# A block kernel's last four tiles in two halves, and the routing logits from centred rows

## The edit

- **Groups.** Routing goes by groups of tiles instead of blocks: `GROUPS = ((0,4), (4,4), (8,4), (12,2), (14,2))`. The last block is two groups of two tiles; `stats3`, `residual3`, `inv_std3`, `norm3`, `route_a/b/c`, `positions`, `scatters` take a group.
- **Down products of the last block.** `last_downs(h, e)` makes expert e's down products for half h (two tiles). In the loop only half 0 is made for the block's experts; half 1 follows behind the loop. Two experts share a bank. All four experts' hidden activations have to be kept: expert 14's go to `kv`, expert 15's to `rot_b` and `qk`. `add_last(h, i)` adds two experts' products of two tiles (4 instructions of 128x128).
- **Logits from centred rows.** `norm3` is split: `centre3` makes (x - mean) * (1 + cb), and PE transposes that; `route_a` makes logit = PSUM * rstd + (sb @ wg), one `scalar_tensor_tensor` of 128x8 per tile in place of one copy of 128x32. `norm3`, the second pass, stands after `route_a`. sb @ wg (`shift_lg`) is made once at the beginning: two transposes (in place of two of eight filler products), one ACT copy, two small products, one DVE copy.
- **Moved.** `positions(b-4)` goes from f = 1 to the end of f = 0, `route_c(b-4)` from f = 2 to the end of f = 0 (behind `stats3`). POOL's `scatters(1)` start at f = 1. From group 2 on the h3 transposes and logits use bank 1 (`B_Q`). ACT's four `high_part` of the last weights come before group 3's copy.
- **One-hots.** One instruction per group writes bf16 `ohb`; `oh` is gone, `route_c` multiplies the first two kinds in one instruction.

The core of the diff:

```
+GROUPS = ((0, 4), (4, 4), (8, 4), (12, 2), (14, 2))
...
+        HALF_BANKS = ((7, 2), (3, 4))
...
+        def route_bank(q):
+            return B_D if q < LAST - 1 else B_Q
...
+        def hidden(e, c):
+            if e < NBLK * E1 - 2:
+                return hid[:, e % 2, c, :]
+            if e == NBLK * E1 - 2:
+                return kv[:].rearrange("p i n -> p (i n)")[:, c * W:(c + 1) * W]
+            half = (rot_b, qk)[c // 2]
...
 # POOL, in and behind the loop
+                if f == 1 and b - 4 == 1:
+                    scatters(1, (1,))
...
-                if f == 2 and live(b - 4):
-                    scatters(b - 4)
-            inv_std(2, LAST)
-            scatters(LAST - 1)
+                if f == 2 and b - 4 == 0:
+                    scatters(0)
+                if f == 2 and b - 4 == 1:
+                    scatters(1, (0,))
+            scatters(LAST - 1, (1,), 0, 3)
+            inv_std3(LAST)
+            scatters(LAST - 1, (1,), 3, 4)
+            scatters(LAST - 1, (0,), 0, 2)
+            inv_std3(LAST + 1)
+            scatters(LAST - 1, (0,), 2, 4)
             scatters(LAST)
+            scatters(LAST + 1)
...
 # DVE
+            def centre3(q):
+                t0, n = GROUPS[q]
+                dve.wait_ge(var_ready[2], q + 1)
+                for t in range(t0, t0 + n):
+                    last = v.scalar_tensor_tensor(h3[:, t, :], x_sb[:, t, :], mv[2][:, t, 0:1],
+                                                  modb[:, t0 // TPB, 2, :], ALU.subtract, ALU.mult)
                 last.then_inc(h3_ready, 1)
+            def norm3(q):
+                ...
+                dve.wait_ge(h3T_ps, q + 1)
+                for t in range(t0, t0 + n):
+                    step(v.scalar_tensor_tensor(h3[:, t, :], h3[:, t, :], rstd[2][:, t:t + 1],
+                                                modb[:, t0 // TPB, 1, :], ALU.mult, ALU.add))
+            def route_a(q):
+                ...
-                step(v.tensor_copy(lg[:], ps[:, B_D, 0:BT * E2].rearrange("p (t e) -> p t e", t=BT)))
+                for j in range(n):
+                    step(v.scalar_tensor_tensor(lg[:, j, :], ps[:, route_bank(q), j * E2:(j + 1) * E2],
+                                                rstd[2][:, t0 + j:t0 + j + 1], shift_lg[:, t0 // TPB, :],
+                                                ALU.mult, ALU.add))
...
             route_b(LAST - 1)
-            add_expert(NBLK * E1 - 2)
-            add_expert(NBLK * E1 - 1)
+            route_c(LAST - 1)
+            add_last(0, 1)
             residual3(LAST)
-            stats(2, LAST, tiles(x_sb, LAST))
-            route_c(LAST - 1)
+            stats3(LAST)
+            centre3(LAST)
+            add_last(1, 0)
+            route_a(LAST)
+            add_last(1, 1)
+            residual3(LAST + 1)
+            stats3(LAST + 1)
+            centre3(LAST + 1)
             norm3(LAST)
-            route_a(LAST)
             route_b(LAST)
             route_c(LAST)
+            route_a(LAST + 1)
+            norm3(LAST + 1)
+            route_b(LAST + 1)
+            route_c(LAST + 1)
...
 # PE
+                    if LAST * E1 <= k < NBLK * E1:
+                        last_downs(0, k)
...
-                        warm(8, B_DN)
+                        shift_transposes()
+                        warm(6, B_DN)
...
-            downs(1)
+            E0 = LAST * E1
+            last_downs(0, E0 + 3)
             positions(LAST - 1)
-            transposes(B_D, tiles(h3, LAST), h3_ready, NBLK, h3T_ps, h3T_ready)
+            last_downs(1, E0)
+            last_downs(1, E0 + 1)
+            h3_transposes(LAST)
+            last_downs(1, E0 + 2)
             route_logits(LAST)
+            last_downs(1, E0 + 3)
             positions(LAST)
+            h3_transposes(LAST + 1)
+            route_logits(LAST + 1)
+            positions(LAST + 1)
```

More of the change, by code:

```diff
@@ L944, in residual3 @@
+            def residual3(q):
+                t, n = GROUPS[q]
+                a_, ga = acc[:, t % BT:t % BT + n], modb[:, t // TPB, 0, None, :].broadcast_to([P, n, D])
+                step(v.tensor_tensor(a_, a_, ga, ALU.mult))
                 after()
-                step(v.tensor_tensor(tiles(x_sb, blk), acc[:], tiles(x_sb, blk), ALU.add))
+                step(v.tensor_tensor(group(x_sb, q), a_, group(x_sb, q), ALU.add))
                 after()
[L948 to L955, removed]
-                after()
[L957 to L960, removed]
-                last.then_inc(h3_ready, 1)
@@ L963, in bc, with stats3 @@
[L963 to L968 removed]
+            def stats3(q):
+                n = GROUPS[q][1]
+                if q >= 1:
+                    dve.wait_ge(var_ready[2], q)
+                for j in range(n):
+                    step(v.bn_stats(st[:, j, :], group(x_sb, q)[:, j, :]))
+                after()
+                for j in range(n):
+                    last = v.bn_aggr(group(mv[2], q)[:, j, :], st[:, j, :])
+                last.then_inc(var_ready[2], 1)
@@ L976, in route_a @@
+                v.tensor_tensor(gt_[:, 0:n], top[:, 0:n, 1], top[:, 0:n, 0], ALU.subtract).then_inc(route_shift, 1)
                 after()
-                step(v.tensor_copy(ex[:], topi[:, :, 0:2].rearrange("p t k -> p k t")))
+                step(v.tensor_copy(ex[:, :, 0:n], topi[:, 0:n, 0:2].rearrange("p t k -> p k t")))
                 after()
[L979 to L983, removed]
+                o = group(ohb, q)
@@ L989, in route_a, with route_b @@
[L989 to L995, removed]
+                dve.wait_ge(onehot_ready, q + 1)
+                if q < NG - 1:
+                    v.tensor_tensor(before[:, q + 1, :], before[:, q, :], chose[:], ALU.add).then_inc(before_ready, 1)
+            def route_b(q):
+                n = GROUPS[q][1]
+                tail = group(h3r, q)
+                v.tensor_copy(tail[:, :, D], group(c_sb[:, C_TOK:C_TOK + TILES], q))
@@ new lines, in shift_transposes, with shift_logits @@
+            def shift_transposes():
+                pe.wait_ge(modb_ready, 1)
+                claim(B_D, shiftT_ready, 1)
+                for b in range(BATCH):
+                    last = m.transpose(ps[:, B_D, b * P:(b + 1) * P], modb[:, b, 1, :], ident)
+                last.then_inc(shiftT_ps, 1)
+            def shift_logits():
+                pe.wait_ge(shiftT_ready, 1)
+                claim(B_D, shift_ready, 1)
+                for b in range(BATCH):
+                    last = mm(ps[:, B_D, b * E2:(b + 1) * E2], h3T[:, b * P:(b + 1) * P], s_sb[:, S_WG:S_WG + E2])
+                last.then_inc(shift_ps, 1)
@@ L1359, in positions @@
-                last = mm(o, ones, before[:, blk, :], start=False)
-                last.then_inc(pos_ps, 1)
+                for t in range(t0, t0 + n):
+                    mm(o, ones, ohb[:, t, :], start=(t == t0), stop=False)
+                mm(o, ones, before[:, q, :], start=False).then_inc(pos_ps, 1)
             def warm(products, bank=B_M):
```

256 lines of the change are left out of this document (169 added, 87 removed).

## The program it belongs to

```
x = x + ga * attn_ref(h, ...)                 # prefix attention, then 4 dense experts (gw, silu)
h = layernorm(x) * (1 + cb) + sb              # h3 in the kernel
logits = h @ wg                               # 8 experts
idx1, idx2 = first and second largest;  g1, g2 = their gates, normalised to sum 1
loc1 = running count of first choices per expert
loc2 = running count of second choices + all first choices of that expert
disp[idx*C + loc] += h    (rows beyond the capacity are dropped)
eo = gelu(disp @ w_gate) @ w_down             # per expert
x = x + gb * (g1 * eo[first] + g2 * eo[second])
```

## The kernel as it stood

| what | value |
|---|---|
| median of 3 runs | 355.49 us (354.25 to 357.48) |
| the profiled execution's own time | 355.77 us |
| its span (first to last instruction) | 353.9 us |
| mean granted TensorE clock | 0.931 of full speed |
| busy: PE, DVE, ACT, POOL | 280.7, 224.2, 148.0, 124.1 us |
| chain that ended last, by engine | PE 55%, DVE 17%, ACT 8%, DMA 6%, POOL 6%, issue 6% |

### Its profile

The page is one execution under the profiler, slowest core; times in us unless marked ns, Lnnn a source line. Parts: engine busy times, 40 slices in busy tenths (PEclk is TensorE's granted clock), DMA queues, the critical chain, the costliest instruction groups (busy, mean ns, idle before and its releaser), DMA issues.

```text
span 353.9 us, 5120 instructions
## 1 busy us (share of the span) xinstructions
PE 280.7 (79%) x1713; PEld 220.9 (62%) x1713; DVE 224.2 (63%) x710; ACT 148.0 (42%) x280; POOL 124.1 (35%) x145
## 2 busy tenths in 40 slices
PE   0797777857799899899899989999242899999900
PEld 0454454435667587667787869879231689999900
DVE  1267999959779888599854854564751356545305
ACT  3444451458634448144453664444030264533200
POOL 3102291193100130413002344407477705646730
PEclk9989999998899999999999999999855799999965
DMA  7995003000300000000000001001011232221137
GB/s 215 398 387 233 3 1 119 2 0 0 119 2 0 0 3 1 2 1 0 2 0 2 1 27 36 3 1 47 15 54 54 80 89 70 75 66 38 52 126 260
DMA packets 14985, 22.88 MB, mean 65 GB/s; under 512 B 1904, under 2 KB 10224, under 8 KB 14320
## 3 DMA queue, kind: packets, MB, share of 16 engines
q1 hardware_dynamic: 12336, 17.26, 14.4%
q0 software_dynamic: 2048, 4.25, 3.6%
q10 hardware_dynamic: 576, 1.05, 0.8%
HBM read 13.02 MB, written 9.54 MB: 64 GB/s over the span
## 4 chain that ended last, share of the span: by engine, by line
PE 55%; DVE 17%; ACT 8%; DMA 6%; issue 6%; POOL 6%; SPq 1%; POOLq 0%; DVEq 0%; ACTq 0%
PE ps L1195 51%; DVE qp L846 2%; DMA wide<-chosen 2%; DMA proj_sb<-in_proj 2%; DVE nd L858 2%; POOL line L395 2%; PE ps L1216 2%; DVE acc L935 2%; DVE kv L837 1%; DVE st L719 1%; POOL rstd L361 1%; ACT hid L579 1%; DVE phi L819 1%; DMA phi<-line 1%; POOL phi L392 1%
## 5 line engine op out<-in xcount | busy, mean ns | idle before, releaser
L1195 PE MATMUL ps<-w_sb,hid 128*128 128x128 f32 x512 | 59.9, 276 | 0.7 <-DVE acc L935 0.7
L1195 PEld LDWEIGHTS ps<-w_sb,hid 128*128 128x128 f32 x512 | 58.7, 192 | 1.9 <-DVE acc L935 0.9
L579 ACT ACTIVATE hid<-ps,s_sb 128x512 f32<-128x512 f32 x64 | 43.3, 686 | 27.1 <-PE ps L1195 26.5
L395 POOL DMA_INDIRECT line<-h3r,dest_i x32 | 31.2, 975 | 25.7 <-DVE dest_i L1031 17.2
L1195 PE MATMUL ps<-kv,c_sb 128*128 128x512 f32 (+1 forms) x96 | 37.4, 498 | 2.2 <-DVE qp L846 2.2
L1195 PE MATMUL ps<-h2h,w1h 128*128 128x512 f32 x80 | 36.7, 459 | 0.5 <-ACT hid L579 0.3
L1195 PE MATMUL ps<-h2l,w1h 128*128 128x512 f32 x80 | 32.4, 405 | 0.0
L1195 PE MATMUL ps<-h2h,w1l 128*128 128x512 f32 x80 | 32.3, 403 | 0.0
L1195 PEld LDWEIGHTS ps<-wd_sb,hid 128*128 128x128 f32 x256 | 29.7, 192 | 0.8 <-ACT hid L273 0.2
L1195 PE MATMUL ps<-wd_sb,hid 128*128 128x128 f32 x256 | 30.0, 275 | 0.0
L846 DVE TENSOR_TENSOR qp<-ps,phi 128x1024 f32<-128x1024 f32 x16 | 19.5, 1219 | 15.0 <-PE ps L1195 15.0
(11 more groups left out here) (200 smaller groups left out, 531.1 us busy)
## 6 DMA issues: line engine op xcount, KB each, us to landing
line<-wuh SPq DMA_DIRECT2D x8, 262.0 KB, 12.5
phi<-line SPq DMA_DIRECT2D x8, 262.0 KB, 2.8
wd_sb<-in_w_down SPq DMA_DIRECT2D x1, 2048.0 KB, 12.1
chosen<-wuh SPq DMA_DIRECT2D x4, 512.0 KB, 11.2
wst<-in_w_up SPq DMA_DIRECT2D x2, 1024.0 KB, 5.0
x_sb<-in_x SPq DMA_DIRECT2D x4, 256.0 KB, 7.7
wst<-in_w SPq DMA_DIRECT2D x1, 1024.0 KB, 8.8
w_sb<-in_w SPq DMA_DIRECT2D x1, 1024.0 KB, 10.0
```

What stands on the lines that cost most here:

```text
L395: g.indirect_dma_start(out=line, out_offset=bass.IndirectOffsetOnAxis(dest_i[:, t, k:k + 1], 0), in_=h3r[:, t, :], in_offset=None).then_in ...
L579: a_.activation(hid[:, e % 2, u % FC, :], ps[:, B_UP[u % 2], :], ACT.Silu, bias=s_sb[:, c:c + 1]).then_inc(hid_ready, 1)
L1195: return m.matmul(o, l, r, start=start, stop=stop)
```

## A guess before measuring

The chain of waits from block 3's end through POOL's eight scatters to the experts' first transposes was taken as the bound. Terms -7.3 + 2.0 = -5.3 from 355.77 gave 350.5 us, range 347.8 to 354.6.

## Timing with the edit

Faster: a run takes 1.0% less time than it did.

The changed kernel takes 352.48 us (median of 4 runs, 350.84 to 353.02), the kernel before beside it 355.87 (4 runs, 354.25 to 357.48): ratio 0.9896, 95% interval 0.9857 to 0.9936, 3.4 us or 1.0% faster. Two more sets of runs of the same two kernels gave 0.9892 (0.9841 to 0.9943) and 0.9857 (0.9825 to 0.989); the three sets together are -3.4, -3.2 and -4.5 us, a mean of -3.7. The forecast was -5.3 (350.5, range 347.8 to 354.6).

What follows compares the result with a forecast made beforehand.

Steps and rivals of the forecast that it cites:

- Part 3: From the end of the down products to the last row in place: ten scatters on POOL, 7.3 us earlier.
- Part 4: Fillers before the experts: triggered later against the last row, they delay the first row transposes, a loss of 2.0 us.
- Rival 1: Fillers before the experts cost nothing, the clock being up or back at once: -7.3, 348.5 us; chance 0.10.
- Part 2: PE to the end of the down products: a hole of 1.7 before group 3's transposes, end at 252.1, 2.8 us later.
- part 1: Loop before the tail: group 0's positions and row numbers, moved to the end of f = 0, cost +0.8 us.
- Rival 3: DVE holds up POOL: ten scatters each wait up to one short instruction of 0.2, +2, 352.5 us; chance 0.08.
- Rival 5: DVE waits for PE's logits, last two tiles' variance at 257 or later: gain 3, not 7.3, 355 us; chance 0.08.
- rival 2: Clock falls at the hole before group 3's transposes, 1.85 to 4.9 us of PE work at half speed: 353.8; chance 0.15.
- the shift's transposes at the beginning: Two transposes wait for ACT with fillers queued behind: taken as 0, about 0.5 us if DVE's wait no longer covers it.
- rival 4: Clock falls at tile 0's ACT wait, block 3's second transposes and before group 3's: +8.1, 358.6 us; chance 0.07.

Runs made afterwards that it cites:

- a1: The changed kernel run once more with no edit, as the measure for others: 351.74 us, ratio 0.9857 to the kernel before.
- e4: Against the changed kernel, group 0's positions and row numbers went back to their old places: 351.35 us, ratio 0.9852.
- e9: Against the changed kernel, 14 filler products were put in the hole before group 3's transposes: 350.27 us, ratio 0.9822.
- e7: Against the changed kernel, a third half expert precedes group 3's transposes and DVE does the last two tiles' statistics before group 3's choice: 349.37 us, ratio 0.9832.
- e8: Against the changed kernel: fillers two rows earlier (20, then 40), eight fillers before the shift's transposes, last half-downs before group 3's transposes: 347.23 us, ratio 0.9739.
- e6: Against the changed kernel, group 1's positions and row numbers went back to their old places: 352.62 us, ratio 0.9924.
- e5: Against the changed kernel, h3 is normalised in both passes before PE transposes it and logits are copied from PSUM: 356.73 us, ratio 1.0036.

## Review

### Why the prediction was right, and where its size was off

The time of 352.5 us lies in the range, but the gain of 3.4 is smaller than the 5.3 of the sum; the prediction gave 0.62 to more than 1%, and the three sets gave 1.0, 0.9 and 1.3%.

**Part 3 held.** Less the 1.6 by which M is late, the variance is ready at 254.7 (forecast 254.95), the first of the ten scatters starts at 256.2 (256.15), the last at 267.7 (267.7), and T0 is 270.0 (270.0). Two misses of a quarter cancel in it: the variance is early, and from it to the first scatter it takes 1.46 (257.77 - 256.31), where 0.1 + 1.1 = 1.2 was taken. Row numbers are there at 259.43 + 0.17 and 263.90 + 0.17 for scatters that start at 260.41 and 265.53, so POOL stays the bound. T0 as it stands moved by 5.7, more than the 5 below which the prediction called itself wrong; in a1, where M is late too and the clock fell, it moved by 3.8.

**Part 4 held.** The transposes come at T0 + 5.0 in the profile. Over the nine profiles with the fillers unchanged, T0 to the third transposes is 8.8 to 10.05, mean 9.7, against 8.05 before: a loss of 0.8 to 2.0, mean 1.7. Rival 1 is out.

**Part 2 held; part 1's move was over-priced.** From group 2's logits to group 3's transposes it takes 248.83 - 239.23 = 9.6 (forecast 9.5), and the hole is 1.90 (1.7). The logits cost 0.63 where the copy cost 0.19, and the saved one-hot instructions pay it back as forecast: choice, second pass, gates and row numbers together run from 239.23 to 245.15, 5.9, where 5.96 was summed. Part 1's move costs 0.2 and not 0.8 (e4), and the half-downs end, less the 1.6 of M, at 251.6, where 252.1 was forecast.

**Rival 3 is out.** The last ten scatters start every 1.25 to 1.38, beside DVE at work and beside DVE idle (the last four: 3.79 / 3 = 1.26). By the rule of the Trainium skill's "SBUF — State Buffer", "Who interferes with whom", a DVE instruction in a two-port mode would have held them up. Apart from the first of the batch, none was late by more than 0.08 (261.67 to 263.01); whether DVE's instructions beside them were in such a mode, no run here shows. **Rival 5** is out: POOL's gap ahead of `inv_std3` ends with the variance at the forecast time.

**The term that was mis-sized: rival 2 was treated as another world, not as a term of the sum.** The prediction gave it 0.15 and argued against it from one wait of 2.01 that wasn't followed by a fall. In fact the same kernel does both: five of the eight profiles with the hole show the fall, at 1.6 each, a little below the 1.85 to 4.9 us of work put at half speed. As a term that is 5/8 x 1.6 = +1.0. With the hole filled (e9) or closed (e7, e8) the fall did not come, in one profile each.

**A smaller one: the shift's transposes at the beginning.** Taken as 0, with 0.5 if the cover is gone. The cover is gone: PE waits 2.65 for ACT with the fillers queued behind it, and the order with the fillers ahead is 0.7 faster (e8 against five profiles with equal stretches). That was the first of rival 4's three places. The rival's sum, slower than before, is far off: no profile of the changed kernel has a fall at 209 to 213, and those at the other two places come in about half of the profiles.

**The sum again, from means over profiles:** M +0.2, M to T0 -7.2 with the clock up and -5.6 with it down, mean -6.2, T0 to the third transposes +1.7: -4.3. The runs gave -3.7, with intervals of 1.2 to 1.8 to either side of each set; the rest of 0.6 is within them and has no cause shown. In the profile of after the parts fell differently (M +1.6, no fall at the hole); that it came out near the median is an accident of two terms.

What stays open: whether the change moves the stretches at 75 to 103 us at all. They differ between executions of the kernel before, too, and two profiles of it, 1.3 apart at M, are too few to tell; so it is open, too, why the 0.7 of the shift's transposes shows as 0.2 in the means of M. The fall at 28 to 33 is priced only as far as block 1: DVE's features start 20.1 behind the shift's transposes in the five profiles without it (order unchanged) and 20.15 to 20.45 in the five with it.

### What to carry to other kernels

When a chain's end moves earlier, look at what is triggered by counts along it: the fillers kept their counts, started 2.5 before the last row was in place instead of 5, and took back a quarter of the gain, which an earlier trigger returned. A hole that a new order opens in PE's stream can have two prices, its length and a slow clock behind it in some executions; close it, or fill it, before judging the order. And split a long kernel at a mark ahead of the change and read the distances from there, in several profiles: a single pair of profiles put 1.6 us in the wrong place here.

### What the runs showed of the hardware that was not expected

- The clock's fall behind one and the same wait varies between executions: 5 of 8 behind the hole of 1.9 (2.29 in e6), 5 of 10 behind the wait of 2.65 at 28 us. With 14 fillers in that hole it did not come, in the one profile taken.
- Fillers that end late are no better than almost none (8.8 to 10.05, mean 9.7, against 9.26 from T0 to the third transposes), those that end in time are better (8.02 and 8.09).
- POOL's 128x2 `tensor_scalar` of the last `inv_std3` took 0.38 in all nine profiles in which DVE made `centre3` from two tensors beside it, 0.22 in e5, where DVE was idle there, and 0.23 and 0.22 in e7 and e8, where DVE made logits from PSUM and one tensor. The Trainium skill, "SBUF — State Buffer", "Who interferes with whom", says that a DVE instruction with two inputs in SBUF contends with a GpSimd instruction that reads it; the 0.15 goes with that.
